# Mixture-of-experts layer on one core: shared expert computed in the routing loop, and wide rows that the expert stage finishes and scatters itself

### What is the reference?

```python
def _L1_ffn_ref(hidden_states, gate_w, shared_gate_w, shared_up_w, shared_down_w, routed_gate_w, routed_up_w, routed_down_w):
    x = hidden_states.reshape(-1, h)                       # 8192 tokens x 128
    shared_out = _swiglu(x, shared_gate_w, shared_up_w, shared_down_w)   # silu(x@g) * (x@u) @ d, 128 -> 256 -> 128
    logits = x @ gate_w                                    # 32 experts
    topk_ids = jnp.argmax(logits, axis=-1)
    scores = jax.nn.sigmoid(jnp.max(logits, axis=-1))[:, None]
    xs = x * scores
    # each token's xs through the swiglu of its own expert, by grouped matmuls over tokens sorted by expert
    return (shared_out + routed_out).reshape(b, s, h)
# earlier sub-layers: token mix with sin/softmax, tanh chain, product attention with output projection Wout
x = x + _layernorm(_L1_ffn_ref(_layernorm(x), ...))
```

### Which lines change?

The shared expert is computed in the routing loop, from the transposed norm while it is on the chip. A routed row grows from 128 to 259 floats: shared part, x, two coefficients (score times the norm's scale and shift) and the token's number, and the scatter moves into a turn of its own. Half of the experts fill their regions upwards and the other half downwards, so that two share one. The expert stage reads each row twice (x with the coefficients, then the whole row some tiles later), scales x on ScalarE, adds the shared part to the expert's result, normalises, adds x and scatters to the output by token; rows without a token are dropped by the bounds of the scatter. It has 96 tiles and eight buffers instead of 95 and four. The last stage, its gather and the table of result rows are gone.

```diff
+ROW = 2 * D + 3
+SCALE_AT, SHIFT_AT, TOKEN_AT = 2 * D, 2 * D + 1, 2 * D + 2
...
-        rows = nc.dram_tensor("expert_rows", (NE * ROOM + P, D), FP32, kind="Internal").ap()
-        results = nc.dram_tensor("expert_results", (NT * P, D), FP32, kind="Internal").ap()
+        rows = nc.dram_tensor("expert_rows", (NROWS + P, ROW), FP32, kind="Internal").ap()
...
-            phase_route(nc, io, x_sb, n_sb, ident, minus_half, passed, weights, onehots, ranks, rows, tables, bases, result_rows)
-            phase_experts(nc, io, ident, passed, weights, shared, rows, results, tables)
-            phase_shared_and_sum(nc, io, x_sb, n_sb, minus_half, passed, shared, result_rows, results)
+            phase_route(nc, io, x_sb, n_sb, ident, minus_half, passed, weights, rows, tables)
+            phase_experts(nc, io, ident, minus_half, passed, weights, rows, tables)
...
+ROOM = TOKENS + 2 * P
+NROWS = NE // 2 * ROOM
+NT = TOKENS // P + NE
...
+        OUT, ADD, MEASURE, LOGITS, CHOOSE, PLACE, SCATTER = 0, 1, 2, 3, 4, 5, 6
+        SKEW = SCATTER
...
+                    engine.dma_start(rows[bass.ds(start, P), :], blank[:, :].bitcast(FP32)).then_inc(tails_in[half], 16)
...
+                def gate_up(i):
+                    u = t - CHOOSE
+                    wait(pe, hid_done, 2 * u + i)
+                    pe.matmul(g_ps[:, :], lhsT=shared_w13[:, 0, i * P:(i + 1) * P], rhs=n4T[:, par, :], start=True, stop=True)
+                    pe.matmul(u_ps[:, :], lhsT=shared_w13[:, 1, i * P:(i + 1) * P], rhs=n4T[:, par, :], start=True, stop=True).then_inc(gu_done, 1)
...
+                if lo <= CHOOSE <= hi:
+                    gate_up(0)
...
+                if lo <= CHOOSE <= hi:
+                    u = t - CHOOSE
+                    gate_up(1)
+                    wait(pe, shared_out, u)
+                    pe.wait_ge(hid_done, 2 * u + 2)
+                    for k in range(TILES):
+                        for i in range(2):
+                            last = pe.matmul(s_ps[:, k * D:(k + 1) * D], lhsT=shared_hidT[:, i, k * P:(k + 1) * P], rhs=shared_w2[:, i, :],
+                                             start=(i == 0), stop=(i == 1))
+                    last.then_inc(shared_done, 1)
...
+                def hidden(i):
+                    u = t - CHOOSE
+                    if i == 0:
+                        wait(dve, shared_done, u)
+                    dve.wait_ge(silu_done, 2 * u + i + 1)
+                    dve.tensor_tensor(shared_hidT[:, i, :], u_ps[:, :], silu[:, :], ALU.mult).then_inc(hid_done, 1)
...
+                    dve.tensor_copy(packed[:, q, :, TOKEN_AT].bitcast(I32), token[:, bass.ds(u * TILES, TILES)])
+                    dve.tensor_tensor(packed[:, q, :, SCALE_AT:SHIFT_AT + 1].rearrange("p k c -> p c k"), coef[:, q, :, :],
+                                      score[:, q, :].unsqueeze(1).to_broadcast([P, 2, TILES]), ALU.mult).then_inc(coef_done, 1)
+                    dve.wait_ge(picked_done, u + 1)
+                    dve.reduce_sum(rank[:, :], picked[:, :, :], axis=AX.X).then_inc(rank_done, 1)
+                if lo <= CHOOSE <= hi:
+                    hidden(0)
...
+                if lo <= ADD <= hi:
+                    u = t - ADD
+                    dve.wait_ge(z_n_done, u + 1)
+                    dve.tensor_tensor(x_sb[:, unit_cols(u)], x_sb[:, unit_cols(u)], z_n[:, :], ALU.add).then_inc(x3_done, 1)
+                if lo <= CHOOSE <= hi:
+                    u = t - CHOOSE
                     wait(dve, place_done, 2 * (u - 1))
                     dve.wait_ge(at_done, u + 1)
-                    dve.tensor_copy(expert[:, par, :], top_at[:, par, :, 0]).then_inc(expert_done, 1)
+                    dve.tensor_copy(expert[:, par, :], top_at[:, :, 0]).then_inc(expert_done, 1)
+                    hidden(1)
...
+                def scatter(k):
+                    pool.indirect_dma_start(out=rows[:, :], out_offset=bass.IndirectOffsetOnAxis(ap=place_at[:, par, k:k + 1], axis=0),
+                                            in_=packed[:, par, k, :], in_offset=None).then_inc(scattered[par], 16)
+                if lo <= SCATTER <= hi:
+                    u = t - SCATTER
+                    wait_apart(pool, place_done, 2 * u + 2, passed)
+                    wait_apart(pool, coef_done, u + 1, passed)
+                    wait_apart(pool, shared_out, u + 1, passed)
+                    for k in range(TILES - 1):
+                        scatter(k)
                 if lo <= MEASURE and ADD <= hi:
-                    scale_norms(norms, pool, t - ADD, q, minus_half, passed)
-                if lo <= PLACE <= hi:
-                    wait_apart(pool, place_done, 2 * (t - PLACE) + 2, passed)
-                    wait_apart(pool, scaled_done, t - PLACE + 1, passed)
-                    for k in range(TILES):
-                        pool.indirect_dma_start(out=rows[:, :], out_offset=bass.IndirectOffsetOnAxis(ap=place_at[:, q, k:k + 1], axis=0),
-                                                in_=scaled[:, q, k * D:(k + 1) * D], in_offset=None).then_inc(scattered[q], 16)
+                    scale_norms(norms, pool, t - ADD, (par + 1) % 2, minus_half, passed)
+                if lo <= SCATTER <= hi:
+                    scatter(TILES - 1)
...
+                def activate(i):
+                    u = t - CHOOSE
+                    wait(act, hid_done, 2 * u + i)
+                    act.wait_ge(gu_done, 2 * u + i + 1)
+                    act.activation(silu[:, :], g_ps[:, :], ACT.Silu).then_inc(silu_done, 1)
...
+                    act.copy(coef[:, q, 0, :], norms["rstd"][:, par, TILES:2 * TILES])
+                    act.copy(coef[:, q, 1, :], norms["shift"][:, par, TILES:2 * TILES]).then_inc(coef_in, 1)
+                if lo <= CHOOSE <= hi:
+                    activate(0)
+                if lo <= PLACE <= hi:
+                    u = t - PLACE
+                    if at(u - 1):
+                        act.wait_ge(scattered[q], (u - q) * 8 * TILES)
+                    act.wait_ge(shared_done, u + 1)
+                    act.copy(packed[:, q, :, 0:D], by_tile(s_ps[:, :]))
+                    act.copy(packed[:, q, :, D:2 * D], by_tile(x_sb[:, unit_cols(u)])).then_inc(shared_out, 1)
...
-                    act.wait_ge(n4T_sb, u + 1)
-                    act.dma_start(n_sb[:, unit_cols(u)], n4T[:, q, :]).then_inc(n4T_kept[q], 16)
...
+                    activate(1)
+                    wait(act, coef_done, u - 1)
                     act.wait_ge(top_done, u + 1)
                     act.activation(score[:, par, :], top[:, par, :, 0], ACT.Sigmoid).then_inc(score_done, 1)
...
-                    for k in range(TILES):
-                        last = act.activation(scaled[:, par, k * D:(k + 1) * D], n4[:, par, k * D:(k + 1) * D], ACT.Copy, scale=score[:, par, k:k + 1])
-                    last.then_inc(scaled_done, 1)
...
+        SLOTS, HELD = 8, 4
...
+        SCALE, ROWS_T, GATE_UP, HIDDEN_T, DOWN, BOTH, NORM, STORE = 0, 1, 2, 4, 5, 6, 8, 9
+        SKEW = STORE
+        BEHIND = 4
...
+                wait_apart(sp, scaled_done, t - SLOTS + 1, passed)
+                sp.dma_start(xs[:, slot, :], rows[bass.ds(first_row, P), D:SHIFT_AT + 1]).then_inc(xs_in[slot], 16)
+            def load_extra(t, slot, first_row):
+                wait_apart(sp, stored[slot], (t - slot) * (16 // SLOTS), passed)
+                sp.dma_start(extra[:, slot, :], rows[bass.ds(first_row, P), :]).then_inc(extra_in[slot], 16)
...
+                if lo <= BOTH <= hi:
+                    u = t - BOTH
+                    wait(dve, normed, u - HELD + 1)
+                    dve.wait_ge(extra_in[both_slot], (u - both_slot) * (16 // SLOTS) + 16)
+                    dve.wait_ge(res_done, u + 1)
+                    dve.tensor_tensor(both[:, held, :], res_ps[par][:, :], extra[:, both_slot, 0:D], ALU.add).then_inc(both_done, 1)
...
+                if lo <= BOTH <= hi:
+                    u = t - BOTH
+                    dve.wait_ge(both_done, u + 1)
+                    dve.bn_stats(stats[:, held, :], both[:, held, :]).then_inc(counted, 1)
+                if lo <= STORE <= hi:
+                    u = t - STORE
+                    dve.wait_ge(normed, u + 1)
+                    dve.tensor_tensor(final[:, store_slot, :], final[:, store_slot, :], extra[:, store_slot, D:2 * D], ALU.add).then_inc(summed, 1)
+                if lo <= BOTH <= hi:
+                    u = t - BOTH
+                    wait_apart(dve, rescaled, u - HELD + 2 - both_slot % 2, passed)
+                    wait_apart(dve, counted, u + 1, passed)
+                    dve.bn_aggr(moments[:, held, :], stats[:, held, :]).then_inc(measured, 1)
...
+            def turn(t, slot, lo, hi):
+                both_slot, store_slot = (slot - BOTH) % SLOTS, (slot - STORE) % SLOTS
+                if lo <= STORE <= hi:
+                    wait_apart(pool, summed, t - STORE + 1, passed)
```

(157 more changed lines are left out.)

334 lines of the change are left out of this document (101 added, 233 removed).

### What does the profiler show before the change?

One profiled execution on the slowest core, in us unless ns is written; L12 is line 12 of the kernel. 1 busy time (PEld: TensorE's weight loads), 2 busy tenths in 40 slices (PEclk: granted clock), 3 DMA queues, 4 the chain that ended last, 5 costly groups with the idle time before them and its releaser, 6 DMA issues. The chain is left out here.

```text
span 1179.5 us, 25714 instructions
## 1 busy us (share of the span) xinstructions
PE 899.2 (76%) x6840; PEld 588.8 (50%) x6841; DVE 736.5 (62%) x2322; ACT 554.9 (47%) x1241; POOL 688.8 (58%) x959
## 2 busy tenths in 40 slices
PE   4577666379999999999999745564349999989884
PEld 1155544246666666666666535454225555554442
DVE  5347888536777777777777636777724444436776
ACT  6425544326566666666666515665314444432110
POOL 6257777657788788887888524777600000007885
PEclk9667876559999999999999755655569999999998
DMA  5000000043444444444444255652242222212222
GB/s 151 20 10 1 1 0 0 1 125 102 133 117 137 138 128 116 130 137 134 123 125 137 77 181 166 199 176 91 72 114 70 68 70 69 68 52 68 74 72 70
DMA packets 135349, 109.80 MB, mean 93 GB/s; under 512 B 14721, under 2 KB 126722, under 8 KB 135298
## 3 DMA queue, kind: packets, MB, share of 16 engines
q1 hardware_dynamic: 112050, 88.65, 26.2%
q10 hardware_dynamic: 19152, 12.17, 3.3%
q0 software_dynamic: 4096, 8.40, 2.5%
HBM read 29.46 MB, written 16.78 MB: 39 GB/s over the span
## 5 line engine op out<-in xcount | busy, mean ns | idle before, releaser
L757 ACT COPY second_sb<-s_ps 128x768 f32<-128x768 f32 x256 | 204.2, 798 | 119.7 <-PE s_ps L642 118.4
L708 DVE TENSOR_TENSOR prod<-s_ps,second_sb 128x768 f32<-128x768 f32 x256 | 232.9, 949 | 13.2 <-ACT second_sb L757 13.2
L1401 POOL DMA_INDIRECT f_routed<-expert_results,f_place_at x64 | 68.5, 1071 | 227.0 <-DVE f_place_at L1357 209.7
L739 POOL TENSOR_SCALAR_AFFINE_SELECT prod<-prod 128x512 f32<-128x512 f32 x256 | 162.4, 634 | 42.8 <-DVE prod L708 40.5
L700 DVE TENSOR_TENSOR rot_parts<-job_ps,rot_table 128x512 f32<-128x512 f32 x128 | 88.5, 692 | 126.2 <-PE job_ps L625 126.2
L625 PE MATMUL job_ps<-n_sb,wproj 128*128 (+1 forms) x512 | 154.8, 427 | 9.1 <-DVE rot_parts L700 8.2
L642 PE MATMUL s_ps<-queries,keys 32*128 32x256 f32 (+1 forms) x2048 | 148.1, 308 | 10.7 <-ACT second_sb L757 7.5
L642 PEld LDWEIGHTS s_ps<-queries,keys 32*128 32x128 f32 x2048 | 106.8, 190 | 84.9 <-ACT second_sb L757 69.1
L730 POOL TENSOR_TENSOR rot<-rot_parts 128x256 f32<-128x256 f32 x128 | 93.6, 731 | 63.7 <-DVE rot_parts L700 63.7
L655 PE MATMUL yT_ps<-prod,vpad 128*32 128x256 f32 (+1 forms) x2048 | 115.0, 344 | 12.7 <-POOL prod L739 12.7
L625 PEld LDWEIGHTS job_ps<-n_sb,wproj 128*128 128x128 f32 x512 | 92.2, 200 | 32.1 <-DVE rot_parts L700 13.4
(11 more groups left out here) (179 smaller groups left out, 1577.0 us busy)
## 6 DMA issues: line engine op xcount, KB each, us to landing
queries<-split SPq DMA_DIRECT2D x192, 128.0 KB, 2.4
keys<-split SPq DMA_DIRECT2D x192, 128.0 KB, 2.4
xs<-expert_rows SPq DMA_DIRECT2D x95, 64.0 KB, 1.8
expert_results<-res ACTq DMA_DIRECT2D x95, 64.0 KB, 1.6
x_sb<-in_L_attn_x SPq DMA_DIRECT2D x16, 256.0 KB, 2.8
xT<-n_sb SPq DMA_DIRECT2D x16, 256.0 KB, 2.4
yT<-n_sb SPq DMA_DIRECT2D x16, 256.0 KB, 2.4
w<-in_routed_gate SPq DMA_DIRECT2D x16, 256.0 KB
```

The lines of the kernel that those rows point to most:

```text
L708: dve.tensor_tensor(prod[:, (k // 2) % 2, 2 * (k % 2):2 * (k % 2) + 2, 0:TRI], s1_ps[k % 2][:, :, 0:TRI], second[:, k % 2, :, :], ALU.mult ...
L739: pool.affine_select(tile, tile, pattern=[[0, 2 * J], [1, P]], compare_op=ALU.is_ge, fill=0.0, base=0, channel_multiplier=-1).then_inc(mas ...
L757: act.copy(second[:, k % 2, :, :], s2_ps[:, :, 0:TRI]).then_inc(second_out, 1)
L1401: pool.indirect_dma_start(out=routed[:, par, k * D:(k + 1) * D], out_offset=None, in_=results[:, :], in_offset=bass.IndirectOffsetOnAxis(a ...
```

### What were the times without the change?

| what | value |
|---|---|
| time, median of 3 runs | 1183.43 us (1183.29 to 1183.59) |
| profiled execution | 1181.24 us, span 1179.5 us |
| busy share of the span: TensorE, VectorE, ScalarE, GpSimd | 76%, 62%, 47%, 58% |
| routing, 780 to 810 us: TensorE busy, granted clock | 17.80 of 30 us, 0.50 |
| experts, 960 to 1000 us: TensorE busy, granted clock | 36.27 of 40 us, 1.00 |
| last stage, 1080 to 1120 us: TensorE busy, granted clock, GpSimd busy | 33.48 of 40 us, 1.00, 32.75 us |

### What was expected?

Routing was taken as bound by a ring through single gate and up PSUM buffers, experts by GpSimd: 1183.4 - 121 + 112 + 10 + 32 + 10 gives about 1226 us, lowered for overlap to 1215 us, range 1150 to 1265.

### Did it help?

Run time went up by 6.9%.

The changed kernel takes 1262.62 us (1258.9 to 1265.54) against 1183.36 us for the kernel before in the same runs: a ratio of 1.069, 95% interval 1.066 to 1.072. The profiled execution has a span of 1263.6 us against 1179.5 us, 84.1 us more.

| stretch | before, us | after, us | difference |
|---|---|---|---|
| start to the first output projection of the routing | 693.1 | 694.0 | +0.9 |
| first to last output projection (16 routing turns) | 118.3 | 159.8 | +41.5 |
| rest of the routing, to the tables | 39.8 | 71.5 | +31.7 |
| tables, blank rows, filling of the expert pipeline | 27.6 | 38.8 | +11.2 |
| first to last down product of the experts | 176.9 | 276.6 | +99.7 |

The account below looks back on a forecast made before the run.

Parts of the forecast that it names:

- The last stage goes away whole: Shared-expert stage at the end of the span, 1058.5 to 1179.5 us: disappears, 121.0 us less, though its work moves elsewhere.
- Experts: GpSimd at 2.3 us a tile sets the pace: Expert stage: one scatter (1.3 us) plus two-column norms (about 1 us) a tile on GpSimd, 32 us more over 96 tiles.
- The drain costs 10 us more: End of the expert stage: the longer drain of its pipeline adds 10 us.
- A routing turn takes 15.5 us: Routing: single gate and up PSUM buffers tie each turn into one ring, 15.5 us against 8.51; sixteen turns add 112 us.
- one more turn 10 us: Routing: one more turn of skew adds about 10 us.
- overlapping hops: Whole sum: some hops will overlap, so about 1226 us was lowered to a forecast of 1215 us.
- The strongest way to the other side: Routing: TensorE keeps full clock, no tables swapped, a turn takes 12 us, time near 1160 us; chance of faster 0.3.

### Why was the prediction wrong?

The direction was right and the size was not: the prediction gave 1215 us (1150 to 1265), 32 us slower; the kernel is 79 us slower, 1262.6 us, near the upper bound of the range.

The main cause of the measured outcome is the expert stage: with the closing work put into its loop a tile takes 2.91 us instead of 1.88, 99.7 us over the stage where 32 us were forecast. GpSimd's own work, 2.4 us a tile, accounts for a part of that about as large as forecast; what comes on top is waiting, for the most part in two cyclic waits that run through engines which execute in a fixed order. Putting only GpSimd's norms ahead of its scatter took the kernel from 1262.6 to 1240.7 us; putting ScalarE's scaling of the rows ahead of its Silu as well took it to 1221.1 us. The same instructions in another order on two engines give back 41.6 of the 79 us; 37.5 us of it lie between the first and the last down product, where 276.6 us became 239.1.

Point by point:

- *The last stage goes away whole, 121.0 us.* Right; the span has nothing after the experts.
- *Experts: GpSimd at 2.3 us a tile sets the pace, 32 us more.* This is the step that failed. GpSimd's own work was sized well: 4.85 us a pair, 2.4 us a tile, where it waits for no other engine. What was left out is that busy time is a floor only if nothing makes the engine wait. In the changed kernel GpSimd was busy for 57% of the stage and yet on the path: scatter, norms, ScalarE's normalisation, Silu, product and the next scatter closed a ring of 5.5 us a pair, longer than 4.85. Behind it lay a second one, which the trace of the run with the norms first shows at 2.37 us a tile: gate, Silu, scaling, transpose, gate. Leaving GpSimd's power and a multiply out of the kernel with the norms first changed nothing (1240.1 us); moving ScalarE's scaling ahead of its Silu then saved 30 us (1209.8 us). The scaling by score and norm, which the prediction did not price, thus cost more by its place than by its 0.49 us.
- *The drain costs 10 us more.* Measured 20.1 us, 22.9 us in all: after the last down product GpSimd finishes pair after pair at 4.8 us each, until its last scatter ends at 1254.1 us; behind that the trace shows no instruction of any engine for the 9.5 us to the end of the span. The tables, the blank rows (now as wide as the routed ones) and the filling took 11.2 us more and were in no term.
- *A routing turn takes 15.5 us, between 13 at full clock and 20 at half, sixteen turns cost 112 us more, and one more turn 10 us.* Too much for the turns, too little for the end. A turn takes 10.7 us where the granted clock is 1.00, and from the first to the last projection the routing lost 41.5 us. The shared expert fits in large part into waits of the old turn. From 785 to 870 us TensorE was busy for 64.1 us at a granted clock of 1.00, before the change for 31.9 us at 0.50. Where the clock was lower (0.50 from 755 to 765 us, 0.74 from 765 to 775) two turns took 15.9 and 15.7 us, about the length that was forecast for all. Tables are swapped in every turn. The load before the Silu at 801.30 us begins while the gate and up products still run, and the Silu starts at 802.60 us, 0.3 us after them; in seven of the sixteen turns, as at 737.37 us, the load begins only when the products are done and holds the Silu up by its whole 1.28 us. The end of the routing lost 31.7 us: the turns without a projection keep the whole ring of the shared expert and ran at a granted clock of 0.72. Routing in all lost 73 us against 122 forecast.
- The two errors, 49 us too much in the routing and 99.7 + 20.1 + 11.2 - 42 = 89 us too little behind it, partly cancelled. The 11 us that were taken off the sum for overlapping hops had no row behind them.
- *The strongest way to the other side: full clock in routing, no swaps, a turn of 12 us and a time near 1160 us.* The clock was full for a part of the routing only and tables were swapped, and yet the turn came out shorter than that, 10.7 us on average. The kernel was slower all the same, since the experts decided.

More slack did not help. With the normalisation and the store one turn later the kernel took 1260.8 us: ScalarE no longer waited for GpSimd's norms (64.1 us in the changed kernel), but now for its rows (13.2 us, where the changed kernel shows no such wait). With the norms first as well it took 1276.9 us. A slot comes free only when its scatter has landed, about 2.35 us after it began, and the load that waits for it holds up the next tile's rows in the same queue. So there are three loops in this stage, and here loosening one tightened another.

The ScalarE, VectorE and GpSimd queues are strictly first in, first out, says the Trainium skill (PSUM — Partial Sum Buffer, section "Engine vs sequencer instructions"). The trace agrees: ScalarE stood 1.85 us before a normalisation, and the Silu behind it started at 1104.83 us, though its gate product had ended at 1103.93 us.

Functions in different sets lie one table load of 1283 ns apart, says the Trainium skill (ScalarE activation tables: per-element evaluation and per-set limits, section "What a function is on this engine"). The trace agrees: Silu and Sigmoid alternate, and there are 32 loads of 1283 ns in sixteen turns, two a turn.

What stays open: with both orders mended a tile still takes 2.52 us, against 1.88 before the change. GpSimd's 2.4 us a tile would explain most of that, but without the power, about 0.6 us a tile less work for GpSimd by estimate (1.2 us a pair), a tile takes 2.46 us, so GpSimd is not the only limit there. In that run ScalarE waited 31.5 us for its rows between 980 and 1170 us, and the granted clock was 0.94 and not 1.00; the landing of the scatters, the clock and GpSimd were not told apart. The price of the table loads by themselves and a routing with a second pair of PSUM buffers were not tried.

### What carries over to other kernels?

When a change hangs a tail onto a software-pipelined loop, add up the loops and not only the engines: follow each new wait around, through every engine that runs in order, until it returns, and divide by the turns that lie between. An engine that is half idle can set the pace. Before more stages or buffers are added, look at where in each engine's turn the instruction stands on which the next tile depends: put the work that starts the next tile ahead of the work that ends the last one.

### What did the hardware show that was not expected?

- Twice the row width cost GpSimd nothing: an indirect scatter of 128 rows took 1012 ns on average at 512 bytes a row and 999 ns at 1036 bytes.
- GpSimd's power is not cheap on few columns: 1671 ns for 8 columns, 722 ns for 2. In the expert stage a scatter after arithmetic began 0.65 to 0.71 us after the last operation, where the next scatter could follow after 0.30 us. This is no price of arithmetic as such: in the routing loop of the changed kernel a scatter followed arithmetic after 0.17 us. What makes the difference was not tested.
- TensorE stood still for 2.4 us once in eight tiles, before the down product, where the program loads the expert numbers of its next pass into registers. Behind the pause shown below the granted clock was down to about half: 0.51 from 1111.5 to 1113 us and 0.58 up to 1115.3, and a gate-and-up product took 1.73 us there against 1.06. Eight tiles took 23.9 us in the changed kernel, four pairs of 5.5 us and about 1.9 us more, in which pause and clock are not told apart:

```profile
1111.88 1.22 PE L1305 MATMUL res_ps<-w,hidT 128*128 x4 [2.42 <-issue]
```

- The pause alone does not bring the clock down: with both orders mended TensorE paused as long (2.43 us at 1105.53), and the granted clock from 980 to 1170 us was 1.00.
